# Rebuilding the prologue of a windowed-attention kernel: order of loads, clears and first products

### Which function is being tuned?

```python
q = (x @ WQ_w + WQ_b).reshape(Bx, Lx, nh, d)
k = (x @ WK_w + WK_b).reshape(Bx, Lx, nh, d)
ak = (ax @ WK_w + WK_b).reshape(Bx, 1, nh, d)
av = (ax @ WV_w + WV_b).reshape(Bx, 1, nh, d)
k_shift = keys of t-1, t, t+1, padded with zeros
K = concat([ak, k_shift]);  V = concat([av, k_shift])
scores = einsum('blhd,blhjd->blhj', q, K) / sqrt(d)
att = einsum('blhj,blhjd->blhd', softmax(scores), V).reshape(Bx, Lx, nh * d)
out = x + att @ WO_w + WO_b
```

### Which lines change?

ScalarE gets a dummy activation first, so that its table is loaded before data are there. The first group of x's transposed table is loaded in two halves of two tiles, the second after the shifts of tile 0. WV, the second group of x and WO are loaded after the shifts of tile 1. TensorE does 12 clearing products instead of 3, then keys of tile 0 in another order, and all queries of tile 0 before the keys of tile 1. A is made transposed by 8 products of 257 columns, with the bias of the query as column 257 of the table, and transposed back; the condition score of tile 0 is made separately (`score_first`). VectorE multiplies tile 0 in two steps, the unshifted keys first. The splits of x's second group and of WO move into the first round of the loop on ScalarE and behind tile 0 on GpSimd.

```diff
@@ sync
             for c in range(KC):
                 sp.dma_start(wq_raw[:, c, :], wq[c * P:(c + 1) * P, :]).then_inc(s_wq[c], 16)
             sp.dma_start(wq_t, wqt.rearrange("(k p) c -> p k c", p=P)).then_inc(s_wqt, 16)
-            load_xt(1)
-            sp.dma_start(wv_raw, wv.rearrange("(k p) e -> p k e", p=P)).then_inc(s_wv, 16)
-            sp.dma_start(wo_raw[:, :, :], wo.rearrange("(k p) c -> p k c", p=P)).then_inc(s_wo, 16)
...
-            for j in range(2):
-                ends(j)
-                shift(j)
+            ends(0)
+            shift(0)
+            sp.dma_start(xt_raw[:, 0, :, GT // 2:], xt_cols[:, :, GT // 2:GT]).then_inc(s_xt[0], 16)
+            ends(1)
+            shift(1)
+            sp.dma_start(wv_raw, wv.rearrange("(k p) e -> p k e", p=P)).then_inc(s_wv, 16)
+            load_xt(1)
+            sp.dma_start(wo_raw[:, :, :], wo.rearrange("(k p) c -> p k c", p=P)).then_inc(s_wo, 16)
             load_x(0)
@@ gpsimd
-            low_x(1)
-            pool.wait_ge(s_wohi, 1)
-            pool.tensor_tensor(wo_lo[:, :, :], wo_raw[:, :, :], wo_hi[:, :, :].bitcast(F32), ALU.subtract).then_inc(s_wolo, 1)
+            pool.wait_ge(s_xthi, 1)
+            pool.tensor_tensor(xt_lo[:, 0, :, GT // 2:], xt_raw[:, 0, :, GT // 2:], xt_hi[:, 0, :, GT // 2:].bitcast(F32),
+                               ALU.subtract).then_inc(s_xtlo, 1)
...
+                if t == 0:
+                    low_x(1)
+                    pool.wait_ge(s_wohi, 1)
+                    pool.tensor_tensor(wo_lo[:, :, :], wo_raw[:, :, :], wo_hi[:, :, :].bitcast(F32),
+                                       ALU.subtract).then_inc(s_wolo, 1)
@@ scalar
-            act.dma_start(xt_raw[:, 0, :, :], xt_cols[:, :, 0:GT]).then_inc(s_xt[0], 16)
+            act.dma_start(xt_raw[:, 0, :, 0:GT // 2], xt_cols[:, :, 0:GT // 2]).then_inc(s_xt0, 16)
...
-            act.wait_ge(s_clear, 1)
-            high_x(0)
+            act.wait_ge(s_zeros, 1)
+            act.activation(inv[:, 0:1], zeros[:, 0:1].bitcast(F32), ACT.Copy).then_inc(s_table, 1)
+            act.wait_ge(s_xt0, 16)
+            act.activation(xt_hi[:, 0, :, 0:GT // 2], xt_raw[:, 0, :, 0:GT // 2], ACT.Copy).then_inc(s_xhi0, 1)
...
             act.wait_ge(s_bq, 16)
+            act.wait_ge(s_clear, 1)
             seed_q(0, 0)
             seed_q(0, 1)
+            seed_q(0, 2)
+            act.wait_ge(s_xt[0], 16)
+            act.activation(xt_hi[:, 0, :, GT // 2:], xt_raw[:, 0, :, GT // 2:], ACT.Copy).then_inc(s_xthi, 1)
             keep_key(1, 0)
             keep_key(1, 1)
-            high_x(1)
-            act.wait_ge(s_wo, 16)
-            act.activation(wo_hi[:, :, :], wo_raw[:, :, :], ACT.Copy).then_inc(s_wohi, 1)
+
+            act.wait_ge(s_at32, 1)
+            act.activation(a_rows, at_ps[1][0:SA, 0:WQT], ACT.Copy).then_inc(s_a, 1)
+            act.wait_ge(s_ata, 1)
+            act.activation(wq_hi[:, :, E:], a_cols, ACT.Copy).then_inc(s_ahi, 1)
+            act.activation(bias[:, E:E + SA], a_const, ACT.Copy).then_inc(s_abias, 1)
...
                 weigh(i - 1, 8, ACT_HEADS)
+                if i == 0:
+                    high_x(1)
+                    act.wait_ge(s_wo, 16)
+                    act.activation(wo_hi[:, :, :], wo_raw[:, :, :], ACT.Copy).then_inc(s_wohi, 1)
@@ vector
+            def multiply_first():
+
+                dve.wait_ge(s_ksb, 2)
+                for n, (c0, c1) in enumerate(QCOLS):
+                    dve.wait_ge(s_q, n + 1)
+                    dve.tensor_tensor(qk[:, CENTRE, c0:c1], q_ps[n][:, 0:c1 - c0], keys[:, 0, CENTRE, c0:c1],
+                                      ALU.mult).then_inc(s_qkc, 1)
+                dve.wait_ge(s_shift[0], 64)
+                dve.wait_ge(s_down[0], 16)
+                dve.wait_ge(s_up[0], 16)
+                for n, (c0, c1) in enumerate(QCOLS):
+                    q = q_ps[n][:, 0:c1 - c0].unsqueeze(1).broadcast_to([P, 2, c1 - c0])
+                    dve.tensor_tensor(qk[:, 0::2, c0:c1], q, keys[:, 0, 0::2, c0:c1], ALU.mult).then_inc(s_qk, 1)
@@ tensor
             def make_a():
+
                 pe.wait_ge(s_akd, 2 * B)
                 pe.wait_ge(s_wqt, 16)
-                for n in range(KC + 1):
-                    for k in range(EC):
-                        w = wq_t[:, k, n * P:(n + 1) * P] if n < KC else bq_col[:, k:k + 1].broadcast_to([P, P])
-                        ins = pe.matmul(at_ps[1][:, n * SA:(n + 1) * SA], w, by_a[:, k * SA:(k + 1) * SA],
-                                        start=n == 0 and k == 0, stop=k == EC - 1, skip_group_check=True)
-                ins.then_inc(s_a, 1)
+                for k in range(EC):
+                    ins = pe.matmul(at_ps[1][0:SA, 0:WQT], by_a[:, k * SA:(k + 1) * SA], wq_t[:, k, :],
+                                    start=k == 0, stop=k == EC - 1)
+                ins.then_inc(s_at32, 1)
+                pe.wait_ge(s_a, 1)
+                pe.wait_ge(s_ident, 1)
+                for n in range(KC):
+                    pe.transpose(at_ps[1][:, AT + n * SA:AT + (n + 1) * SA], a_rows[:, n * P:(n + 1) * P], ident[0:SA, 0:SA])
+                pe.transpose(a_const, a_rows[:, C:WQT].broadcast_to([SA, P]), ident[0:SA, 0:SA]).then_inc(s_ata, 1)
...
             pe.wait_ge(s_zeros, 1)
-            for to in q_ps:
-                ins = pe.matmul(to[:, :], zeros[:, 0:P], zeros, start=True, stop=True)
+            for n in range(CLEARS):
+                ins = pe.matmul(q_ps[n % NQ][:, :], zeros[:, 0:P], zeros, start=True, stop=True)
             ins.then_inc(s_clear, 1)
-            key(0)
+            key_first()
             pe.wait_ge(s_col, 16)
             cond_columns(wk_raw, s_ak)
+            for n in range(NQ):
+                query(0, n)
             key(1)
-            query(0, 0)
-            query(0, 1)
             make_a()
+            score_first()
...
-                if i < NT:
+                if 0 < i < NT:
                     query(i, 2)
                 if i == 0:
                     pe.wait_ge(s_wv, 16)
                     cond_columns(wv_raw, s_av)
```

More of the change, by code:

```diff
@@ L25, in program @@
     HALF = 512
+    CLEARS = 12
     SCALE = float(D) ** -0.5
@@ L91, in program @@
         bo_row = y[:, 1, :]
+        WQT = C + 1
+        a_rows = y[0:SA, :, :].rearrange("p a c -> p (a c)")[:, 0:WQT]
         by_v = x_raw[:, 1, :, :].rearrange("p t c -> p (t c)")
@@ L96, in program @@
                                   for n in range(3))
-        wq_t = keys[:, RING - 1, :, :].rearrange("p s e -> p (s e)")[:, 0:EC * C].rearrange("p (k c) -> p k c", k=EC)
+        wq_t = keys[:, RING - 1, :, :].rearrange("p s e -> p (s e)")[:, 0:EC * WQT].rearrange("p (k c) -> p k c", k=EC)
         zeros = at_hi[:, 1, EC // 2:, :].rearrange("p k t -> p (k t)")
@@ L113, in program @@
             sem("s_al0"), sem("s_al1"), sem("s_nbk"))
-        s_clear = sem("s_clear")
+        s_clear, s_table = sem("s_clear"), sem("s_table")
+        s_xt0, s_xhi0, s_xlo0 = sem("s_xt0_first"), sem("s_xhi0"), sem("s_xlo0")
+        s_at32, s_ata, s_score0, s_qa0, s_qkc = (sem("s_at32"), sem("s_ata"), sem("s_score0"), sem("s_qa0"),
+                                               sem("s_qkc"))
         s_wkhi, s_wklo, s_wqhi, s_wqlo = sem("s_wkhi"), sem("s_wklo"), sem("s_wqhi"), sem("s_wqlo")
@@ L141, in after @@
                 eng.wait_ge(s, v)
+        AT = WQT + 7
+        a_cols = at_ps[1][:, AT:AT + KC * SA].rearrange("p (k h) -> p k h", k=KC)
+        a_const = at_ps[1][:, AT + KC * SA:AT + (KC + 1) * SA]
         def out_bank(t):
@@ L261, in _ @@
                 after(pool, s_at[1], t - 1)
-                if t < 2:
+                if t == 0:
+                    pool.wait_ge(s_wklo, KC)
                     pool.wait_ge(s_wqlo, KC)
+                    pool.wait_ge(s_ak, 1)
+                if t == 1:
                     pool.wait_ge(s_av, 1)
@@ L276, in _ @@
                                    ALU.add).then_inc(s_att, 1)
+                if t == 0:
+                    low_x(1)
+                    pool.wait_ge(s_wohi, 1)
+                    pool.tensor_tensor(wo_lo[:, :, :], wo_raw[:, :, :], wo_hi[:, :, :].bitcast(F32),
+                                       ALU.subtract).then_inc(s_wolo, 1)
         @block.scalar
         def _(act):
-            act.dma_start(xt_raw[:, 0, :, :], xt_cols[:, :, 0:GT]).then_inc(s_xt[0], 16)
+            act.dma_start(xt_raw[:, 0, :, 0:GT // 2], xt_cols[:, :, 0:GT // 2]).then_inc(s_xt0, 16)
+            act.dma_start(nbk_row[:, :], row(bk)).then_inc(s_bkrow, 16)
             act.dma_start(col[:, :], cols).then_inc(s_col, 16)
-            act.dma_start(nbk_row[:, :], row(bk)).then_inc(s_bkrow, 16)
             act.dma_start(bias[:, 0:E], row(bq).broadcast_to([P, E])).then_inc(s_bq, 16)
@@ L303, in seed_q @@
                 after(act, s_qk, NQ * (t - 1) + n + 1)
-                if n == NQ - 1:
-                    after(act, s_alpha, t)
+                if n == NQ - 1 and t > 0:
+                    act.wait_ge(s_alpha, t)
```

(85 more changed lines are left out.)

### Where does the old version spend its time?

How to read it: one execution, slowest core, us unless ns; L and a number is a source line. 1 busy time by engine, 2 the same in 40 slices (tenths; PEclk the granted TensorE clock), 3 DMA queues, 4 the chain that set the end, 5 groups by cost and what they waited for, 6 DMA issues and landing times.

```text
span 229.9 us, 3555 instructions
## 1 busy us (share of the span) xinstructions
PE 197.8 (86%) x1171; PEld 177.9 (77%) x1171; DVE 163.5 (71%) x203; ACT 135.5 (59%) x414; POOL 146.9 (64%) x63
## 2 busy tenths in 40 slices
PE   2099989999595999799999997999999999796585
PEld 1089889888484989798889887888989898695574
DVE  0451019249996788788979796978888887999830
ACT  0841510054557486866859595958586675955930
POOL 1530290037685939695998869599979696998000
PEclk9996785599979799999999999999999999998899
DMA  6999390017634224454354607070834335100001
GB/s 188 392 385 335 76 247 25 0 45 231 168 108 116 68 64 144 114 182 116 93 162 135 194 16 206 5 205 19 248 94 145 113 97 158 49 23 23 0 27 46
DMA packets 14823, 29.08 MB, mean 127 GB/s; under 512 B 2675, under 2 KB 8820, under 8 KB 14805
## 3 DMA queue, kind: packets, MB, share of 16 engines
q1 hardware_dynamic: 14240, 27.80, 40.5%
q10 hardware_dynamic: 564, 1.07, 1.4%
HBM read 9.98 MB, written 2.10 MB: 53 GB/s over the span
## 4 chain that ended last, share of the span: by engine, by line
PE 56%; ACT 25%; issue 9%; DVE 6%; DMA 2%; ACTq 0%; DVEq 0%
ACT weighted L321 16%; PE bank L530 16%; PE bank L531 13%; PE bank L532 13%; PE bank L597 5%; PE bank L564 5%; ACT bank L401 3%; DMA xt_raw<-in_xt 2%; PE bank L574 2%; ACT y L388 2%; DVE qk L442 2%; DVE bank L459 1%; ACT keys L299 1%; DVE x_raw L494 1%; ACT xt_hi L290 1%
## 5 line engine op out<-in xcount | busy, mean ns | idle before, releaser
L268 POOL TENSOR_TENSOR weighted<-keys,alpha 128x2176 f32<-128x2176 f32 x15 | 57.7, 3844 | 17.0 <-DVE alpha L480 17.0
L442 DVE TENSOR_TENSOR qk<-bank,keys 128x1152 f32<-128x1152 f32 (+1 forms) x48 | 57.0, 1221 | 8.9 <-PE bank L532 8.5
L321 ACT ACTIVATE weighted<-keys,alpha 128x64 f32<-128x64 f32 x226 | 58.6, 340 | 0.1
L459 DVE TENSOR_REDUCE bank<-qk 128x48 f32<-128x3072 f32 x16 | 53.6, 3353 | 0.1
L275 POOL TENSOR_TENSOR weighted<-weighted 128x1024 f32<-128x1024 f32 x15 | 35.7, 2380 | 25.5 <-ACT weighted L321 25.3
L530 PE MATMUL bank<-wo_hi,at_hi 128*128 128x256 f32 x128 | 37.8, 295 | 16.3 <-ACT bank L401 13.4
L530 PEld LDWEIGHTS bank<-wo_hi,at_hi 128*128 128x128 f32 x128 | 24.3, 190 | 21.7 <-issue 21.1
L530 PE MATMUL bank<-wq_hi,xt_hi 128*128 128x384 f32 (+1 forms) x96 | 36.2, 377 | 1.8 <-ACT bank L307 1.8
L530 PE MATMUL bank<-wk_hi,xt_hi 128*128 128x512 f32 x64 | 29.8, 466 | 8.6 <-DVE wk_lo L414 8.6
L271 POOL TENSOR_TENSOR weighted<-weighted 128x1024 f32<-128x1024 f32 x15 | 36.0, 2400 | 1.2
L531 PE MATMUL bank<-wo_hi,at_lo 128*128 128x256 f32 x128 | 36.2, 283 | 0.0
(11 more groups left out here) (66 smaller groups left out, 286.8 us busy)
## 6 DMA issues: line engine op xcount, KB each, us to landing
keys<-keys SPq DMA_DIRECT2D x32, 448.0 KB, 4.3
x_raw<-in_x SPq DMA_DIRECT2D x4, 512.0 KB, 4.2
out<-y SPq DMA_DIRECT2D x16, 128.0 KB, 2.5
keys<-keys SPq DMA_DIRECT2D x32, 60.0 KB, 4.2
xt_raw<-in_xt SPq DMA_DIRECT2D x3, 512.0 KB, 5.0
weighted<-in_wk SPq DMA_DIRECT2D x2, 512.0 KB, 5.6
weighted<-in_wq SPq DMA_DIRECT2D x2, 512.0 KB, 9.5
keys<-in_wqt SPq DMA_DIRECT2D x1, 1024.0 KB, 12.5
```

The costliest lines, as they stand in the source:

```text
L268: pool.tensor_tensor(now.rearrange("p (h d) -> p h d", d=D), of.rearrange("p (h d) -> p h d", d=D), a, ALU.mult).then_inc(s_wm, 1)
L321: ins = act.activation(weighted[:, t % 2, 2, c0:c0 + D], keys[:, t % RING, 2, c0:c0 + D], ACT.Copy, scale=alpha[:, t % 2, S0 + k:S0 + k + 1])
L442: dve.tensor_tensor(qk[:, :, c0:c1], q, keys[:, t % RING, :, c0:c1], ALU.mult).then_inc(s_qk, 1)
L459: dve.tensor_reduce(s[:, 1:, :], qk[:, :, :].rearrange("p s (h d) -> p s h d", d=D), AX_X, ALU.add).then_inc(s_score, 1)
```

### How long did it take before?

| what | value |
|---|---|
| median of 3 runs | 231.46 us |
| profiled execution, its time | 231.69 us |
| its span in the profile | 229.9 us |
| granted TensorE clock, mean | 0.933 |
| TensorE busy | 197.8 us (86%) |
| VectorE busy | 163.5 us (71%) |
| GpSimd busy | 146.9 us (64%) |
| ScalarE busy | 135.5 us (59%) |
| first alpha starts (16 in all) | 49.3 us |
| last alpha starts | 211.8 us |

### What did the forecast say?

The prologue was taken to be bound by the order in which TensorE, ScalarE and the DMA queue reach the first exp. 231.5 + 3.2 (later exp) + 1.3 (GpSimd's splits) = 236.0 us, range 230.5 to 240.0.

### What happened to the run time?

Run time went up by 0.58%.

The kernel became slightly slower: 233.22 us median against 232.04 us for the kernel before, 14 runs each; the ratio is 1.0058 (95% interval 1.0034 to 1.0083). The profiled execution took 233.03 us with a span of 231.2 us, against 231.69 and 229.9 us before.

The account below looks back on a forecast made before the run.

Parts of the forecast that it names:

- the first exp (+3.2): End of the prologue: the exp that starts the loop comes at 52.0 us, 3.2 us later than before.
- GpSimd (+1.3): Between tiles 0 and 1: GpSimd's added splits lose 1.3 us, the loop's waits absorbing most of their 6.8 us.
- the sum: Whole kernel: 231.5 + 3.2 (later exp) + 1.3 (GpSimd's splits) = 236.0 us.
- What bounds the front: Prologue: the order in which TensorE, ScalarE and the DMA queue reach the first exp; tile 2's key copies stand ahead.
- What the shorter front gives: Prologue: early table load, earlier first product and fewer products for A save some 5 us of TensorE's time.
- A's 48 narrow products: Prologue on TensorE: 48 narrow products, 3.65 us for the first 32, become 8 wide ones.
- ScalarE's splits ahead of the exp: ScalarE's queue: splits of x (estimate 1.0 us) and WO (1.90) now also stand ahead of the first exp.
- WV landed at 36.5 us: Prologue DMA: WV's transfer, moved behind tile 1's shifts, is issued at 30.5 us and lands at 36.5 us.
- TensorE's idle time: Prologue, ahead of the products with WV: TensorE idles some 8 us after WV's transfer moves later.
- The block at the low clock: From WV's products to the end of the wait for the exp: the same 12.6 us at low clock, to 49.1.
- GpSimd's splits between tiles 0 and 1: GpSimd gets wo_lo (4.51 us) and xt_lo (estimate 2.3) there; loop waits absorb most, 1.3 us lost.

### Why was the prediction wrong?

The prediction was 236.0 us, 4.5 us slower, with a range from 230.5 us; measured were +1.2 us (233.22 against 232.04 us). The main cause of the outcome: the first exp, with which the loop starts, hangs on the products with WV on TensorE and on ScalarE's queue, and a front that makes VectorE ready 8.5 us earlier moved neither forward enough. With WV's transfer and products and the moved splits taken out of the exp's way, and GpSimd's splits ahead of the loop, the same kernel took 220.55 us, 0.949 of the time before.

The forecast had the right direction, but partly by luck. It laid all 4.5 us to the first exp (+3.2) and to GpSimd (+1.3). In the profiled executions the first alpha came 0.6 us later, the way to alpha 3 was 0.7 us shorter, and the whole 1.3 us of the spans arose in the tail, for which the sum had no term.

**What bounds the front: right.** It was said that the copies of tile 2's key, behind WV's products, hold the first exp. VectorE's wait for it grew from 7.06 to 16.16 us. Moving WV's transfer and products to an earlier place, and nothing else, gave 226.05 us.

**What the shorter front gives: too small.** The forecast was some 5 us of TensorE's time; VectorE was ready for the first exp 8.5 us earlier, at 33.25 instead of 41.74 us. The forecast also spoke of A's 48 narrow products. The code issues 24, and each stands in the trace as two matmuls, as do the 8 wide ones ("x16"). A took TensorE from 28.04 to 33.77 us before and 3.67 us after, which is 2.1 us less.

**ScalarE's splits ahead of the exp, forecast at 2.9 us: right.** From the last key copy to the exp it took 3.65 us in the changed kernel and 0.91 us with the splits moved forward, so they cost 2.74 us, and that kernel took 229.09 us.

**WV landed at 36.5 us: the step that failed most.** The forecast put the shifts that need tile 1's key copies only 1 us earlier than before, WV's issue behind them at 30.5 us and its landing 6 us later. The trace shows the first issue that needs those copies at 23.01 us (26.57 before), WV's issue at 28.11 us and its transfer 5.2 us long, landed at 33.3 us. So the products began at 33.38 us, 3.1 us earlier than forecast and 2.8 us earlier than before the change. ScalarE did wait for the late half of the first x table, as foreseen, but not for long: that half landed at 21.38 us, and TensorE had finished tile 1's key at about 21.1 us. The forecast also laid TensorE's idle time to the transfer alone. With the transfer early and nothing else changed, the products began at 33.39 us all the same and the time was 232.82 us. TensorE has a second wait ahead of them, 5.46 us in the changed kernel against 0.87 us for the transfer: six small score products of tile 0 need a split of 0.22 us that VectorE does only behind its first long reduction.

**The block at the low clock: right in length.** From the first WV product to the second copy of tile 2's key it took 12.16 us (33.38 to 45.54), before 11.51 us (36.16 to 47.67). In the changed kernel the mean granted clock is 0.52 in it, behind TensorE's idle time of 5.5 us. So the account of the exp is -2.8 for the start, +0.65 for the block, +2.74 for the splits: +0.6 us. Forecast were +0.3, 0 and +2.9, together +3.2 us; the start is the term that was mis-sized, by 3.1 us.

**GpSimd's splits between tiles 0 and 1, forecast at 1.3 us: about right in size, but hidden.** The size was given without a row behind it. GpSimd's instructions from xt_lo to wo_lo end at 68.9 us, and tile 1's weighting begins 6.2 us behind its alpha. TensorE then waits for tile 1's weighted keys:

```profile
77.66 1.10 PE L682 MATMUL bank<-ident,weighted 128*128 128x128 f32 x8 [0.99 <-POOL weighted L291]
```

This wait, 0.90 to 0.99 us, stands in all five profiles with these splits between the tiles, and in none of the three without. From alpha 2 to alpha 3 it took 11.96 us before the change and 13.03 us after it. With WV's transfer and products early it took 12.94 us, and 11.79 us when the splits went early too. That is 1.1 to 1.2 us, each time with one slow stretch of TensorE in that part. With only ScalarE's splits moved forward there was no slow stretch in it, and it took 11.49 us in spite of the wait. The second pair also differs in ScalarE's splits, which run ahead of the first exp. What the sum lacked is the part before: from alpha 1 to alpha 2 it took 11.74 us before the change and 9.96 us after it. TensorE had a slow stretch there before (granted clock 0.54 to 0.60) and none after; that the stretch is the cause is argued and was not tested. The two together give the 0.7 us by which the way to alpha 3 became shorter.

**What the sum did not have: where TensorE's slow stretch falls.** Up to the last alpha the profiled executions of the two kernels are level (211.83 and 211.75 us). The 1.3 us between their spans arise in the tail, where one stretch at 0.5 lies at 210.5 to 213.9 us before and at 219.2 to 222.6 us after. In a second profile of the changed kernel the tail was as before and the excess arose ahead of the last alpha, behind a further slow stretch at 201.5 to 205 us. Over all eight profiles the tail was long exactly where the stretch fell late in it. The lowest of 14 times differ by 1.3 us too, 232.68 against 231.37 us. That the difference of the medians has this source in all 14 runs is still argued from the profiles and is not shown. What settles where the stretch falls stays open.

### What carries over to other kernels?

A faster front is worth only what reaches the first instruction of the loop: follow the queues of all engines back from it, and price each instruction that stands ahead of it though it doesn't need to. Where a wait is charged to a transfer, look for a second wait that ends at nearly the same time; here an earlier transfer alone gave 0.3 us, which is within the noise, and with the products also moved ahead of the second wait 7 us. Work that is moved "out of the prologue" into a loop's first round can land ahead of that round's critical step, while the engine idles for 17 us just before. A cost in the loop is compared between profiles whose slow stretches lie alike; otherwise the clock can hide it, as it seems to have hidden GpSimd's 1.1 us here.

### What did the runs show of the hardware?

VectorE's copy of 128x8 elements ended in each of the eight profiles within 0.1 us of GpSimd's instruction that ran beside it. Timeline of the changed kernel:

```profile
50.26 3.84 POOL L284 TENSOR_TENSOR weighted<-keys,alpha 128x2176 f32<-128x2176 f32 x1 [26.90 <-DVE alpha L535]
...
50.90 3.23 DVE L549 COPY x_raw<-col 128x8 f32<-128x8 f32 x1
54.16 3.49 DVE L471 TENSOR_TENSOR qk<-bank,keys 128x1152 f32<-128x1152 f32 x3
```

GpSimd's weighting ends at 54.10 us and the copy at 54.13 us. With WV's transfer and products and all four splits early, GpSimd was still in the WO split, until 43.49 us, and the copy ended at 43.52 us, after 1.30 us. VectorE then came to tile 1's scores 1.9 us sooner, and alpha 1 followed alpha 0 after 10.50 us instead of 12.43. The Trainium skill, "SBUF — State Buffer", "Who interferes with whom", says that a VectorE copy in a two-port mode and a GpSimd instruction exclude each other for the whole of the instruction; both traces agree in their times. In which mode the copy ran they don't show, and that the lock is the cause was not tested by itself.

In the changed kernel the 16 narrow products with WV, which stand in the trace as 32 matmuls, took 6.98 us at the granted clock 0.50 (1.2 GHz). The 16 of the same shape with WK, which start at 10.25 us where it is 1.00 (2.4 GHz), took 3.63 us. So the place of such a block matters as well as its length.

The tail from the last alpha to the span's end had two lengths over the eight profiles. It was 18.0 to 18.1 us in the four where TensorE's stretch at 0.5 lay around the last alpha, and 19.4 to 19.5 us in the four where it began 6.5 to 7.5 us behind it. The same slow stretch thus cost 1.4 us or nothing by its place.
